# An audio encoder layer on one core: every engine's order rewritten, the gelu line kept in another buffer

**Profiler page.** One profiled execution on the slowest core, in us unless ns is written; L12 is line 12 of the kernel. 1 busy time (PEld: TensorE's weight loads), 2 busy tenths in 40 slices (PEclk: granted clock), 3 DMA queues, 4 the chain that ended last, 5 costly groups with the idle time before them and its releaser, 6 DMA issues. The chain is left out here.

```text
span 296.2 us, 4149 instructions
## 1 busy us (share of the span) xinstructions
PE 252.2 (85%) x1507; PEld 223.2 (75%) x1507; DVE 217.9 (74%) x351; ACT 207.4 (70%) x305; POOL 54.8 (18%) x76
## 2 busy tenths in 40 slices
PE   0699677977979999999999999999999896699661
PEld 0287367766859897989798979897989796599650
DVE  7665752396888897789778977897789588936931
ACT  1155346658799889888988898889888884757530
POOL 7563220041003300330033003300330002000000
PEclk9999959999999999999999999999999999579798
DMA  7985530080062012601360135010001000001012
GB/s 209 297 245 157 159 98 0 7 253 0 2 189 68 2 56 78 181 0 57 81 179 0 55 91 169 2 55 0 2 1 57 0 1 2 0 0 55 2 55 55
DMA packets 21017, 21.63 MB, mean 73 GB/s; under 512 B 921, under 2 KB 20739, under 8 KB 20996
## 3 DMA queue, kind: packets, MB, share of 16 engines
q1 hardware_dynamic: 19977, 20.35, 24.6%
q10 hardware_dynamic: 1019, 1.00, 1.2%
HBM read 18.10 MB, written 3.24 MB: 72 GB/s over the span
## 5 line engine op out<-in xcount | busy, mean ns | idle before, releaser
L1055 PE MATMUL psH<-x_h,w_h 128*128 128x400 f32 x128 | 48.7, 380 | 5.7 <-DVE x_l L693 4.6
L482 ACT ACTIVATE kq<-psH,b_q 128x400 int32<-128x400 f32 x64 | 36.7, 599 | 18.4 <-PE psH L1055 18.1
L1143 PE MATMUL psB<-gl_h,w_h 128*128 128x400 f32 x128 | 46.5, 363 | 2.2 <-ACT gl_h L410 2.2
L1055 PE MATMUL psH<-x_h,w_l 128*128 128x400 f32 x128 | 45.8, 358 | 0.0
L1055 PE MATMUL psH<-x_l,w_h 128*128 128x400 f32 x128 | 45.7, 357 | 0.0
L366 POOL TENSOR_TENSOR vareps<-moments,eps 128x4 f32<-128x4 f32 x14 | 13.0, 930 | 173.2 <-DVE moments L798 173.2
L1143 PE MATMUL psB<-gl_h,w_l 128*128 128x400 f32 x128 | 44.5, 347 | 0.0
L1055 PEld LDWEIGHTS psH<-x_h,w_h 128*128 128x128 f32 x128 | 25.3, 198 | 10.4 <-issue 5.8
L857 DVE TENSOR_TENSOR g<-g 128x1600 f32<-128x1600 f32 x16 | 29.0, 1810 | 4.5 <-ACT g L489 4.5
L410 ACT ACTIVATE gl_h<-kq 128x1600 fp32r<-128x1600 int32 x16 | 24.7, 1541 | 8.9 <-DVE kq L869 8.9
L863 DVE SCALAR_TENSOR_TENSOR g<-kq,g 128x1600 f32<-128x1600 int32 x16 | 29.2, 1822 | 0.9
(11 more groups left out here) (145 smaller groups left out, 523.4 us busy)
## 6 DMA issues: line engine op xcount, KB each, us to landing
xs<-in_x SPq DMA_DIRECT2D x14, 512.0 KB, 5.9
xs<-in_x SPq DMA_DIRECT2D x7, 448.0 KB, 4.2
xs<-in_x SPq DMA_DIRECT2D x7, 384.0 KB, 7.5
out<-h SPq DMA_DIRECT2D x23, 100.0 KB
g<-in_L_ffn_w SPq DMA_DIRECT2D x2, 1024.0 KB, 9.6
xs<-in_x SPq DMA_DIRECT2D x4, 256.0 KB, 6.8
seg<-in_L_attn_W_qkv ACTq DMA_DIRECT2D x1, 768.0 KB, 6.0
out<-h SPq DMA_DIRECT2D x7, 96.0 KB
```

What stands on the lines that cost most here:

```text
L482: nc.scalar.activation(kq[:, q, c % HALF, :], psH[:, c % 2, 0:COLS], ACT.Identity, bias=b1_q[:, c:c + 1], scale=QUANT).then_inc(k_ready, 1)
L1055: last = nc.tensor.matmul(dst, lhs(a, c), rhs(b, c), start=(n == 0), stop=(n == len(terms) - 1))
L1143: nc.tensor.matmul(dst, w[:, c, d * P:(d + 1) * P], gl_h[:, c, :], start=(c == 0 and w is w2_h), stop=False)
```

**Starting point.**

| | before |
|---|---|
| median of 3 runs, us | 297.12 (296.96 to 297.17) |
| the profiled execution, us | 298.32 |
| span of its core, us | 296.2 |
| busy: TensorE, its weight loads, VectorE, ScalarE, GpSimd, us | 252.2, 223.2, 217.9, 207.4, 54.8 |

**Reference program.**

```python
def low(y, h0):                       # 8 taps, stride 2, padded; applied twice: 375 -> 191 -> 99
    ...
h = low(low(x))
# attention, one head of 256:
q, k, v = layernorm(h) @ W_qkv.T      # h is 32 x 99 x 256
h = h + softmax(q * 256**-0.5 @ k.T) @ v
# feed-forward, 256 -> 1024 -> 256, fixed point with 8 fraction bits:
a = round256(layernorm(h) @ w1 + b1)
a = round256(interp(a, 33 points of exact gelu on [-4, 4]))
h = h + round256(a @ w2 + b2)
```

**Modification.**

- The orders of steps of TensorE, VectorE, ScalarE and GpSimd are rewritten, in the opening (which now also holds group 0), the middle rounds and the closing (the last three groups, now one list). No matmul is added or dropped; gelu's two calls are separate steps, and so are the two roundings of the output and the down projection's quarters (output half d, feature half q).
- The result of the gelu line goes to `seg` and no longer to `kq`; so the next quantizing into `kq` waits for the rise (`line_done`) and the next segments wait for the copy of the line to `gl_h` (`g_ready`).
- The merged products of the attention weights, `qk_f` and `wv_f`, lie in `kq` and no longer in the second half of `xn`.
- The band matrix is made by VectorE alone; before, GpSimd made the part from column 133 on.
- The load of the attention weights moves from ScalarE's queue to SyncE's, between the two halves of the first group.
- Waits that the new orders need are written out in TensorE's list.

```diff
@@ -172,7 +175,8 @@
         offset, bands = (y[0:MID, 1, :, :].rearrange("p b d -> p (b d)")[:, v * BAND:(v + 1) * BAND]
                          for v in range(2))
         placed = raw(kq, TAPS, BAND)[0:MID, :, :]
-        qk_f, wv_f = (xn[:, 1, w * DC:(w + 1) * DC, :] for w in range(2))
+        qk_f, wv_f = (kq[:, 1, :, :].bitcast(F32).rearrange("p c n -> p (c n)")[:, w * DC * D:(w + 1) * DC * D].rearrange(
+            "p (c d) -> p c d", c=DC) for w in range(2))
...
+        def part(k, q):
+            size = FC // (LAST_PARTS if k.n == NG - 1 else 2)
+            half, first = divmod(q * size, HALF)
+            return half, slice(first, first + size), 2 * k.n + q + 1, 2 * k.n + half - 1
...
@@ -295,6 +280,8 @@
                 for j in range(BLOCKS):
                     sp.dma_start(xs[0:x_rows[j], j, batches(i), :],
                                  x_v[0, x_row[j]:x_row[j] + x_rows[j], batches(i), :]).then_inc(x_half[i], 16)
+                if i == 0:
+                    sp.dma_start(wqkv_raw, w_qkv.rearrange("(c p) d -> p c d", p=P)).then_inc(qkv_in, 16)
...
                                     pattern=[[0, LANE]], channel_multiplier=-1).then_inc(offsets_made, 1)
-            pool.wait_ge(offsets_made, 4)
-            band_sums(pool, nc.gpsimd, second_at[0], BAND, second_band)
             nc.gpsimd.memset(ident[:, :], 0.0).then_inc(cleared, 1)
...
-            band_masks(second_at[0], BAND).then_inc(second_band, 1)
-            band_sums(dve, nc.vector, 0, second_at[0], first_band)
-            nc.vector.memset(ones[:, :].bitcast(F32), 1.0)
+            band_masks(second_at[0], BAND).then_inc(band_steps, 1)
+            dve.wait_ge(h0_in, 16)
+            dve.wait_ge(band_steps, 1)
+            nc.vector.tensor_tensor(placed, placed, taps[:, :].unsqueeze(2).broadcast_to([MID, TAPS, BAND]),
+                                    ALU.mult).then_inc(band_steps, 1)
+            dve.wait_ge(band_steps, 2)
+            nc.vector.tensor_tensor(placed[:, 0:4, :], placed[:, 0:4, :], placed[:, 4:8, :],
+                                    ALU.add).then_inc(band_steps, 1)
+            dve.wait_ge(band_steps, 3)
+            nc.vector.tensor_tensor(placed[:, 0:2, :], placed[:, 0:2, :], placed[:, 2:4, :],
+                                    ALU.add).then_inc(band_steps, 1)
+            dve.wait_ge(band_steps, 4)
+            nc.vector.tensor_tensor(bands[:, :], placed[:, 0, :], placed[:, 1, :], ALU.add).then_inc(band_steps, 1)
             nc.vector.memset(b2_parts[:, :].bitcast(F32), 0.0)
...
@@ -476,33 +488,40 @@
                 q = c // HALF
                 act.wait_ge(h_done, FC * k.n + c + 1)
                 if c % HALF == 0:
-                    after(act, g_ready, 2 * k.n + q - 1)
-                    after(act, kq_split, 2 * k.n + q - 1)
+                    after(act, line_done, 2 * k.n + q - 1)
+                if k.n == 0 and c == HALF:
+                    act.wait_ge(qkv_low, 2)
                 nc.scalar.activation(kq[:, q, c % HALF, :], psH[:, c % 2, 0:COLS], ACT.Identity,
                                      bias=b1_q[:, c:c + 1], scale=QUANT).then_inc(k_ready, 1)
...
+            def gelu_here(k, q):
+                half, chunks, done, _ = part(k, q)
+                act.wait_ge(seg_ready, done)
+                if k.n == 0:
+                    act.wait_ge(w2_low, 2)
+                nc.scalar.activation(g0[:, half, chunks, :], seg[:, half, chunks, :], ACT.Gelu, scale=1.0 / QUANT)
+            def gelu_next(k, q):
+                half, chunks, done, _ = part(k, q)
+                if k.n == 0:
+                    act.wait_ge(w1_low, DC)
+                    act.wait_ge(w1_squared, DC)
+                nc.scalar.activation(g1[:, half, chunks, :], seg[:, half, chunks, :], ACT.Gelu,
+                                     bias=next_seg[:, 0:1], scale=1.0 / QUANT).then_inc(gelu_done, 1)
             def unquantize(k, q):
-                act.wait_ge(m_ready, 2 * k.n + q + 1)
+                half, chunks, done, _ = part(k, q)
+                act.wait_ge(m_ready, done)
                 after(act, fo_done, DC * k.n)
-                copy(gl_h[:, q * HALF:(q + 1) * HALF, :], kq[:, q, :, :], 1.0 / QUANT).then_inc(g_ready, 1)
...
             def segments(k, q):
-                dve.wait_ge(k_ready, FC * k.n + (q + 1) * HALF)
-                nc.vector.tensor_scalar(seg[:, q, :, :], kq[:, q, :, :], -SEG, None,
+                half, chunks, done, before = part(k, q)
+                dve.wait_ge(k_ready, FC * k.n + half * HALF + chunks.stop)
+                after(dve, g_ready, before)
+                after(dve, m_split, before)
+                nc.vector.tensor_scalar(seg[:, half, chunks, :], kq[:, half, chunks, :], -SEG, None,
                                         ALU.bitwise_and).then_inc(seg_ready, 1)
...
             def lines(k, q):
-                dve.wait_ge(line_done, 2 * k.n + q + 1)
-                nc.vector.scalar_tensor_tensor(out=kq[:, q, :, :], in0=g0[:, q, :, :], scalar=QUANT,
-                                               in1=g1[:, q, :, :], op0=ALU.mult, op1=ALU.add).then_inc(m_ready, 1)
...
+                half, chunks, done, _ = part(k, q)
+                dve.wait_ge(line_done, done)
+                nc.vector.scalar_tensor_tensor(out=seg[:, half, chunks, :], in0=g0[:, half, chunks, :], scalar=QUANT,
+                                               in1=g1[:, half, chunks, :], op0=ALU.mult,
+                                               op1=ALU.add).then_inc(m_ready, 1)
...
+            def closing():
+                g5, g6, g7 = Group(NG - 3), Group(NG - 2), Group(NG - 1)
+                unquantize(g5, 0)
+                copy_t(g7)
+                copy_v(g7)
+                quantize(g6, 0)
+                quantize(g6, 1)
+                softmax(g7)
+                quantize(g6, 2)
+                quantize(g6, 3)
+                copy_p(g7)
+                gelu_here(g6, 0)
+                quantize(g6, 4)
+                gelu_next(g6, 0)
+                quantize(g6, 5)
+                unquantize(g5, 1)
+                quantize(g6, 6)
+                quantize(g6, 7)
+                split_x2(g7)
+                gelu_here(g6, 1)
+                round_out(g5, 0)
+                gelu_next(g6, 1)
+                quantize(g7, 0)
+                quantize(g7, 1)
+                unquantize(g6, 0)
+                quantize(g7, 2)
+                quantize(g7, 3)
+                round_out(g5, 1)
+                quantize(g7, 4)
+                gelu_here(g7, 0)
+                gelu_next(g7, 0)
+                quantize(g7, 5)
+                unquantize(g6, 1)
+                quantize(g7, 6)
+                quantize(g7, 7)
+                gelu_here(g7, 1)
+                gelu_next(g7, 1)
+                unquantize(g7, 0)
+                round_out(g6, 0)
+                round_out(g6, 1)
+                unquantize(g7, 1)
+                round_out(g7, 0)
+                round_out(g7, 1)
+                store_second_blocks(g7)
+            run(act, opening, iteration, closing)
...
+            def closing():
+                g5, g6, g7 = Group(NG - 3), Group(NG - 2), Group(NG - 1)
+                slopes(g5, 1)
+                rises(g5, 1)
+                row_tops(g7)
+                lines(g5, 1)
+                inverse_sums(g7)
+                segments(g6, 0)
+                rests(g6, 0)
+                remainders(g5, 1)
+                residual(g7)
+                moments_of(g7, 1, h1[:, g7.ring, :, :], h1_ready)
+                slopes(g6, 0)
+                normalize(g7)
+                segments(g6, 1)
+                rises(g6, 0)
+                split_x2(g7)
+                rests(g6, 1)
+                lines(g6, 0)
+                slopes(g6, 1)
+                remainders(g6, 0)
+                rises(g6, 1)
+                segments(g7, 0)
+                rests(g7, 0)
+                lines(g6, 1)
+                remainders(g6, 1)
+                slopes(g7, 0)
+                rises(g7, 0)
+                segments(g7, 1)
+                lines(g7, 0)
+                rests(g7, 1)
+                slopes(g7, 1)
+                rises(g7, 1)
+                lines(g7, 1)
+                finish(g5)
+                remainders(g7, 0)
+                remainders(g7, 1)
+                finish(g6)
+                finish(g7)
+            run(dve, opening, iteration, closing)
...
+            def opening():
+                g0, g1, g2 = Group(0), Group(1), Group(2)
+                lowpass_matrix()
+                transposed_b1()
                 half_low_pass(0)
                 half_low_pass(1)
                 product_qk()
+                transposed_wv()
                 half_transposes(0, 0, psB)
-                transposed_wv()
                 half_transposes(0, 1, psB)
-                pe.wait_ge(qk_whole, 1)
+                pe.wait_ge(lowpass_made, 1)
                 half_queries(0)
-                pe.wait_ge(wv_whole, 1)
```

(254 more changed lines are left out.)

510 lines of the change are left out of this document (169 added, 341 removed).

**Effect.** Faster: a run takes 5.6% less time than it did.

The changed kernel takes 280.4 to 280.8 us: its ratio to the kernel before is 0.9444 (95% interval 0.9422 to 0.9467), 16.5 us less than 297.1. Two of its four executions took 285.0 and 286.2 us at a lower granted clock and are left out of the ratio; with them the plain median is 282.88. The forecast was 288.0 with a range of 282 to 294.5; the direction was right, the size too small.

What follows compares the result with a forecast made beforehand. TensorE's busy time was taken to bound the middle, input transfers the opening, and ScalarE's quantizing and gelu, then VectorE's serial gelu line, the end. 0.5 + 6.5 + 2 = 9 us off 297.1 gave 288.1, predicted as 288.0, range 282 to 294.5.

Steps and rivals of the forecast that it cites:

- 0.5 us from the middle: Middle, 74 to 248 us: the new order only shifts work by a few places, so 0.5 us gained.
- 6.5 from the end: From 248 us to the end: 5.5 us from TensorE's gaps and half-clock time, plus 1 us from VectorE's final gelu line.
- 2 from the opening: Opening: earlier TensorE start and second-half softmax, limited by input transfers still holding the second half of x; 2 us.
- the busy share as a floor: Middle: TensorE busy 167.63 of 174 us with no matmuls removed, so at most 6.4 us can come back.
- TensorE's holes and the half clock before the last up chunk: 248 to 260 us: 5.4 us of gaps and some half-clock time return; 5.5 us, as ScalarE soon becomes the limit.
- 1 us behind it: Last 25.1 us: earlier slope and rise take out 1.8 us, group 6's transpose gives 0.8 back; 1 us gained.
- The 1.8 us that leave the chain: Last 25.1 us: first half's slope and rise move ahead of the last segments, shortening VectorE's serial gelu line by 1.8 us.
- the counted path: Opening: VectorE alone finishes the band about 0.8 us sooner and both scores come before values and copies; 2 us counted.
- The feared loss: Five middle rounds: ScalarE's paired gelus hold TensorE's transposes some 2.5 us each; with half the end's gain, 304 us; slower 0.09.

**Why the prediction was wrong.**

The forecast was 288.0 us (282 to 294.5), by 0.5 us from the middle, 6.5 from the end and 2 from the opening. The ratio puts the changed kernel at 280.6 us. The gains were 7.35, 9.7 and 0.27 us of the span: the middle's term is the step that failed, and the closing's was too small.

**Main cause of the outcome.** The rewritten orders of the engines, in two places: 9.7 us in the closing and 7.35 in the five middle rounds. With the closing's orders alone put back, the closing took 66.0 us instead of 57.2. With the middle's orders alone put back each round took 29.5 us instead of 28.6, which is 4.65 of the 7.35; the other 2.7 stand in the first middle round and come from the new opening. The new buffer of the gelu line gives the rounds nothing by itself: with it in place and the middle's order old, they were as long as before. What it does in the closing was not tried apart.

**The middle, the step that failed.** The forecast read the busy share as a floor: TensorE busy for 167.63 of 174 us, so at most 6.4 us could come back, and 0.5 us was counted, as the order only shifts work by a few places. Both parts were wrong: in the five middle rounds TensorE was idle for 4.27 us before, and 7.35 came back.
- A busy microsecond of TensorE is not a microsecond of work. A matmul of 400 columns shows 0.34 us and the next one starts 0.18 us later. So a hole partly hides behind the last one's tail. Before, the first matmul of the values started 0.80 us after the last up matmul, and 0.19 us after it once the wait was gone; of the 0.61 us between, only 0.46 shows as a wait. The same 188 matmuls show 29.08 us busy before and 28.60 after. What was to be had stands in the starts, not in the busy time. By the Trainium skill, page "Perfetto Trace Analysis", section "Identifying the Most-Contended Engine", matmul busy time is not a good measure of how close TensorE is to its peak, because its instructions are pipelined; the trace agrees, with the 0.34 and 0.18 us above.
- In each of the five rounds before, TensorE waited 0.45 us for the split of x1 (the low part of a later group's normalized rows, made by VectorE) ahead of the values. The chain to it is one of places in line: scores, softmax, quantizing 2 and 3 on ScalarE, segments, rests, residual, moments on VectorE, GpSimd's deviation, normalizing, split. ScalarE's second unquantizing, 1.5 us that nobody on this chain needs, stood in front of quantizing 2 and 3, and residual stood behind segments. Moving just this (ScalarE's unquantizing behind quantizing 3, TensorE's transposes and attend ahead) on the kernel before brought the segments from 8.7 to 7.7 us after the scores, normalizing from 18.0 to 16.5, and rounds of 28.7. That is 0.8 of 0.93 us. Whether ScalarE's move would do it without TensorE's was not tried, and the rest, about 0.1 us, is not taken apart.
- The rise (gelu's second VectorE step, 1.8 us) moved into VectorE's idle time gives nothing: rounds were 28.54 us with it put back. GpSimd's deviation takes 2.67 us beside it instead of 1.01, so the normalizing waits as much longer. Moved alone in the kernel before, it made the rounds 30.42 us. TensorE's earlier attend, moved alone there with ScalarE's copy of the probabilities, left them at 29.78.
- The first middle round gained 2.7 us more than the others. It depends on the opening: with the new opening and the old round order it took 29.53 us, with the old opening and the new front of the round 32.76, before 32.20. In the kernel before ScalarE waits there for group 0's line:

```profile
80.91 1.54 ACT L410 ACTIVATE gl_h<-kq 128x1600 fp32r<-128x1600 int32 x1 [1.99 <-DVE kq L869]
```

The copy of v and two quantizings stand behind it, and TensorE waits. After, the copy of v has gone ahead, and the line is ready when its turn comes at 78.29. Which of the opening's moves does it was not tried.

**The closing: mechanism right, size off.** Counted were 5.5 us for TensorE's holes and the half clock before the last up chunk, and 1 us behind it. Measured: 9.80 and -0.12. Ahead of the chunk the holes shrank by 4.5 us (6.84 to 2.32) and the work shown as busy by 5.3 (33.65 to 28.37), of which about 1.5 us is a quarter of a down product that now runs behind the chunk; most of the rest is put down to the clock, granted at 0.87 before and 1.00 after, and was not measured apart. The mis-sized term is the clock and the moved work: ScalarE did not become the limit as early as was assumed, since TensorE's only wait for its quantizing in this stretch was 0.40 us. A wait of 1.81 us for VectorE's normalized rows is most of what is left. Group 5's second-half products, kept back for the hole, are worth 1.8 of it: with them put ahead again the closing took 59.05 us, and the clock fell to 0.69 for 5 us. Behind the last chunk, the slope and rise of the first half did go ahead of the last segments, but the chunks now come so early that the rise is not done: segments start 2.94 us after the chunk's start instead of 1.93. The 1.8 us that leave the chain are mostly eaten by that wait, and the transpose of group 6 has the finish of group 5 in front of it.

**The opening: 2 us counted, 0.27 measured up to group 2's scores.** The 2.7 us of the first middle round depend on the opening too, so together it gave about 2.9 us. No run shows that these come by the counted path, an earlier start and earlier scores, so that 2 is near them counts as luck. VectorE's band is ready 0.74 us sooner (8.56 for 9.30), as counted. But the attention weights' load now stands in the queue between the halves of x, and the second half's low pass starts at 15.26 instead of 13.0. With the load put back on ScalarE's queue it starts at 13.42 and group 1's scores come up to 2.0 us sooner, of which at most 0.84 remain at group 2's; another kernel with the load in its new place started the second half at 14.71, so part of this is chance. In the changed kernel the scores of group 1 come 2.4 us sooner than before even so; then ScalarE waits, in the kernel after, with group 1's softmax behind it:

```profile
54.66 2.08 ACT L440 ACTIVATE xn<-y,shift,rstd 128x256 f32<-128x256 f32 x4 [3.32 <-POOL shift L362]
56.64 0.32 ACT L477 ACTIVATE probs<-psC,minus_top 128x99 f32<-128x99 f32 x1
```

The row maxima were ready at 54.10, and the softmax starts at 56.64. That this order eats the lead was read from the trace and not tried.

**The feared loss** (both gelu calls together hold TensorE's transposes in each round, 304 us) did not come: the changed rounds have no hole.

**What to carry to other kernels.**

Measure a steady loop by the distance between the same instruction in two rounds, and compare it with the issue intervals of its matmuls; a busy share of 98% still hid 3% here. Then follow the wait that is left back through the queues, step by step: an operation that the chain doesn't need may stand in line in front of one that it does, on an engine that looks neither busy nor late. Test such a chain by moving all its places together, since one alone may give nothing (rounds of 29.78 us for 29.53) or cost time (30.42).

**What the runs showed of the hardware.**

- GpSimd's power of 128x4 elements took 1.01 us alone and 2.67 us when VectorE's scalar_tensor_tensor of 1,600 columns, two inputs from SBUF, began just before it. An idle stretch of VectorE that waits for GpSimd is not free for every VectorE operation. The Trainium skill, page "SBUF — State Buffer", section "Who interferes with whom", says that a VectorE instruction with two SBUF inputs contends with a GpSimd instruction that reads SBUF; the trace agrees, 1.66 us longer in each middle round.
- The same code was granted different clocks. The kernel with the closing's orders put back has the changed kernel's opening word for word; between 40 and 54 us it was granted 0.88 and the changed kernel 1.00:

```profile
40.00:54.00 14.00, 12.50 (x72) 10.30 (x73) 7.44 (x19) 9.15 (x14) 3.17 (x5) 0.88 0.52 149
```

Its first twelve up matmuls took 3.58 us and the changed kernel's 2.25, behind holes of the same length (0.92, 1.6 and 1.25 us), and its scores of group 1 came at 53.11 instead of 50.67. The kernels with the middle's orders and with the front of the rounds put back have that opening too: between 40 and 54 us they were granted 0.76, and their scores of group 2 came at 83.32 and 82.60 instead of 78.70. A change worth 2 us in the opening can't be read from one trace here.
